# Layer 0 of a four-layer graph network on one core: product evictions to VectorE, beta's row seeded in PSUM, degrees per pair on GpSimd, new orders

**Profile.** How to read it: one execution, slowest core, us unless ns; L and a number is a source line. 1 busy time by engine, 2 the same in 40 slices (tenths; PEclk the granted TensorE clock), 3 DMA queues, 4 the chain that set the end, 5 groups by cost and what they waited for, 6 DMA issues and landing times.

```text
span 2692.3 us, 46039 instructions
## 1 busy us (share of the span) xinstructions
PE 2587.2 (96%) x12770; PEld 2164.0 (80%) x12770; DVE 1915.4 (71%) x4213; ACT 1518.4 (56%) x2827; POOL 1715.4 (64%) x2487
## 2 busy tenths in 40 slices
PE   7988999999989999999999999999999999899999
PEld 6877777777777788888888888888888887788887
DVE  8887877777778866656666666666676767677776
ACT  5555555555555565444454445656666666666665
POOL 6586766766666776333333334777767677877776
PEclk9999999999999999999999999999999999999999
DMA  3111111111111132111111111222222223344443
GB/s 130 53 53 38 43 37 33 37 37 37 37 41 43 37 108 75 42 58 41 58 45 55 49 51 65 93 94 78 93 80 89 78 93 107 122 152 148 137 141 123
DMA packets 146547, 197.41 MB, mean 73 GB/s; under 512 B 55603, under 2 KB 55603, under 8 KB 146486
## 3 DMA queue, kind: packets, MB, share of 16 engines
q1 hardware_dynamic: 138560, 183.55, 21.1%
q10 hardware_dynamic: 7926, 13.13, 1.5%
HBM read 129.52 MB, written 67.11 MB: 73 GB/s over the span
## 4 chain that ended last, share of the span: by engine, by line
PE 86%; DVE 6%; issue 3%; POOL 2%; ACT 2%; DMA 1%; ACTq 0%; POOLq 0%; SPq 0%; DVEq 0%
PE ps L734 25%; PE ps L736 24%; PE ps L735 24%; PE ps L751 6%; PE ps L776 4%; PE ps L754 2%; POOL w_lo L1774 1%; DVE deg L1427 1%; DVE deg L1430 1%; DVE deg L1435 1%; ACT wide L1037 0%; DVE deg L1425 0%; DVE wide L1443 0%; DVE x_res L1509 0%; ACT wide L1040 0%
## 5 line engine op out<-in xcount | busy, mean ns | idle before, releaser
L734 PE MATMUL ps<-w_hi,col_hi 128*128 128x512 f32 x2152 | 861.2, 400 | 5.0 <-DVE w_lo L1366 3.2
L736 PE MATMUL ps<-w_hi,col_lo 128*128 128x512 f32 x2152 | 843.0, 392 | 0.0
L735 PE MATMUL ps<-w_lo,col_hi 128*128 128x512 f32 x2152 | 841.9, 391 | 0.0
L736 PEld LDWEIGHTS ps<-w_hi,col_lo 128*128 128x128 f32 x2152 | 406.1, 189 | 88.9
L734 PEld LDWEIGHTS ps<-w_hi,col_hi 128*128 128x128 f32 x2152 | 407.0, 189 | 85.9 <-DVE col_lo L1366 4.7
L735 PEld LDWEIGHTS ps<-w_lo,col_hi 128*128 128x128 f32 x2152 | 407.5, 189 | 77.8
L734 PE MATMUL ps<-w_hi 128*128 128x512 f32 x736 | 306.1, 416 | 44.2 <-ACT wide L1040 32.1
L1037 ACT ACTIVATE col_hi<-ps 128x512 fp32r<-128x512 f32 x456 | 258.8, 577 | 143.2 <-PE ps L754 90.7
L1774 POOL TENSOR_TENSOR row_lo<-normed,row_hi 128x512 fp32r<-128x512 f32 x160 | 209.8, 1311 | 175.2 <-ACT row_hi L1037 174.4
L736 PE MATMUL ps<-w_hi,w_lo 128*128 128x512 f32 x736 | 295.8, 402 | 0.0
L735 PE MATMUL ps<-w_lo,w_hi 128*128 128x512 f32 x736 | 295.3, 401 | 0.0
(11 more groups left out here) (194 smaller groups left out, 5453.1 us busy)
## 6 DMA issues: line engine op xcount, KB each, us to landing
out<-x_res SPq DMA_DIRECT2D x256, 256.0 KB, 2.0
x_in<-out SPq DMA_DIRECT2D x192, 256.0 KB, 2.8
x_res<-out SPq DMA_DIRECT2D x128, 256.0 KB, 3.4
x_in<-x SPq DMA_DIRECT2D x64, 256.0 KB, 2.6
adj_in<-adj_t SPq DMA_DIRECT2D x96, 64.0 KB, 2.4
raw<-wk ACTq DMA_DIRECT2D x14, 256.0 KB, 3.4
raw<-w ACTq DMA_DIRECT2D x12, 256.0 KB, 2.8
raw<-w_t ACTq DMA_DIRECT2D x10, 256.0 KB, 4.1
```

Source lines behind the costliest of these rows:

```text
L734: nc.tensor.matmul(out_ap, lhs_hi, rhs_hi, start=start, stop=False, **checks)
L735: nc.tensor.matmul(out_ap, lhs_hi, rhs_lo, start=False, stop=False, **checks)
L736: return nc.tensor.matmul(out_ap, lhs_lo, rhs_hi, start=False, stop=stop, **checks)
```

**Starting point.**

- Median of three runs: 2690.61 us (2688.8 to 2691.57)
- Profiled execution: 2694.1 us; span 2692.3 us; mean granted TensorE clock 0.986
- PE busy: 2587.2 us, 96%
- PEld busy: 2164.0 us, 80%
- DVE busy: 1915.4 us, 71%
- ACT busy: 1518.4 us, 56%
- POOL busy: 1715.4 us, 64%
- DMA: 73 GB/s over the span

**Reference program.**

```
def hypergraph_conv(x, adj, W, b):
    H = (adj != 0);  w = adj's first row
    xw = x @ W.T
    Dn = einsum('nce,ne->nc', H, w);  Dn = where(Dn > 0, 1 / Dn, 0)
    Be = H.sum(axis=1);               Be = where(Be > 0, 1 / Be, 0)
    m = Be[:, :, None] * einsum('nce,nch->neh', H, xw)
    return Dn[:, :, None] * einsum('nce,neh->nch', H, m) + b
h = relu(hypergraph_conv(h, adj, W1, b1))      # 512 -> 1024
h = layer_norm(h, gamma, beta)
y = hypergraph_conv(h, adj, W2, b2)            # 1024 -> 512
x = x + (y + h_in)
```

**Modification.**

1. Steps `q1`, `p6` and `s5` go from ACT to DVE, and the instruction is now scalar_tensor_tensor: PSUM times D_OUT plus the bias row `b0a_bc`. POOL's `b11`, `b22`, `b12` go.
2. `seedb`: ACT copies `beta_bc` into bank 1 of the slot; `lina` waits for it and adds onto it. DVE's `residb` goes, and with it M's row sum (ACT) and DM_SUM.
3. `deg` runs once for each pair, when that pair's two degrees are there: ACT takes max(degree, 0), POOL does four operations on 2 columns (add the smallest normal number, power -1, times the positive part, times the inverse). DVE's six go.
4. New lists for groups 0, 1, 2 to 14 and 15. `ENGINE_ORDERS` is empty, so every engine follows the one list. In the prologue, `deg` stands on ACT behind `split_weights(4)` and on POOL behind `split` of tile 3.

```
 # ACT
-                if name == "q1": ... scale_copy(wide[:, 2 * t, 0:F], ps[:, 2 * t, 1, :], deg[:, D_OUT, ...])
-                if name == "p6": ...
-                if name == "s5": ...
+                if name == "deg":
+                    of = slice(2 * t, 2 * t + 2)
+                    act.wait_ge(s0["d_sum"], n(g, 2 * t + 1))
+                    if not first(g):
+                        act.wait_ge(s0["degree"], nd(g, t) - 8)
+                    relu(deg[:, D_POS, of], deg[:, D_SUM, of]).then_inc(s0["d_pos"], 1)
+                if name == "seedb":
+                    if seven(g):
+                        wait_pair0(act, "corners", "c11" if t % 2 else "c21", g, t // 2)
+                    else:
+                        act.wait_ge(s0["corners"], i)
+                    if first(g):
+                        act.wait_ge(s["vec_out"], 1)
+                    copy(ps[:, t, 1, :], beta_bc[:]).then_inc(s0["seedb"], 1)
-                    nc.scalar.activation(adj_hi[:, t, :], ps[:, t, 1, 0:P], ACT.Copy, accum_out=deg[:, M_SUM, t:t + 1])
+                    copy(adj_hi[:, t, :], ps[:, t, 1, 0:P]).then_inc(s0["m_hi"], 1)
 # DVE
+            def scaled(out_ap, in_ap, t, half):
+                return V.scalar_tensor_tensor(out_ap, in_ap, deg[:, D_OUT, t:t + 1], b0a_bc[:, half, :], ALU.mult, ALU.add)
+                if name == "q1":
+                    wait_pair0(dve, "products", "p1", g, t)
+                    wait_pair0(dve, "sums", "s4", g, t)
+                    dve.wait_ge(s0["degree"], nd(g, t))
+                    scaled(wide[:, 2 * t, 0:F], ps[:, 2 * t, 1, :], 2 * t, 0).then_inc(sp2["copied"], 1)
+                if name == "p6": ... scaled(wide[:, 2 * t, F:HID], ps[:, 2 * t, 1, :], 2 * t, 1)
+                if name == "s5": ... scaled(wide[:, 2 * t + 1, F:HID], ps[:, 2 * t, 0, :], 2 * t + 1, 1)
-                if name == "deg": ... six instructions
-                if name == "residb": ...
 # PE
                 if name == "lina":
                     pe.wait_ge(s0["tra_lo"], i)
-                    if seven(g):
-                        wait_pair0(pe, "corners", "c11" if t % 2 else "c21", g, t // 2)
+                    pe.wait_ge(s0["seedb"], i)
-                    linear(1, t, PLACE[0][2], stop=False)
+                    linear(1, t, PLACE[0][2], start=False, stop=False, skip_group_check=True)
 # POOL
-                if name in ("b11", "b22", "b12"): ... tensor_tensor(at, at, b0a_bc[:, half, :], ALU.add)
+                if name == "deg":
+                    if not first(g):
+                        pool.wait_ge(s["final"], n(g, 2 * t + 1) - SLOTS)
+                    pool.wait_ge(s0["d_pos"], g * 2 + (t + 1))
+                    ... D_SAFE = D_POS + tiny; D_INV = D_SAFE ** -1; D_ONE = D_INV * D_POS; D_OUT = D_ONE * D_INV
```

More of the change, by code:

```diff
@@ L40, in order_hyper @@
     return [
[L41 to L50, removed]
+        ("lin1", 0), ("mid", 0), ("adj0", 3), ("lin1", 1), ("mid", 1), ("adj0hi", 3), ("midnorm", 0),
+        ("midnorm", 1), ("resid", 0), ("lin1", 2), ("resid", 1), ("tra", 0), ("seedb", 0), ("lin1", 3), ("mid", 2),
+        ("tra", 1), ("mid", 3), ("resid", 2), ("seedb", 1), ("midnorm", 2), ("trb", 0), ("lina", 0),
+        ("hprep_n", 0), ("lina", 1), ("stats_n", 0), ("hprep_n", 1), ("midnorm", 3), ("tra", 2), ("hprep_n", 2),
+        ("trb", 1), ("tra", 3), ("seedb", 2), ("hprep_n", 3), ("resid", 3), ("seedb", 3), ("linb", 0),
+        ("binc_n", 0), ("binc_n", 1), ("trb", 2), ("binc_n", 2), ("lina", 2), ("stats_n", 1), ("stats_n", 2),
+        ("linb", 1), ("lina", 3), ("stats_n", 3), ("adjb", 0), ("trb", 3), ("norm_n", 0), ("norm_n", 1),
+        ("hyp_n", 0), ("binc_n", 3), ("norm_n", 2), ("linb", 2), ("split_n", 0), ("adjb", 1), ("hyp_n", 1),
+        ("split_n", 1), ("linb", 3), ("split_n", 2), ("adjb", 2), ("hyp_n", 2), ("adj0_n", 0), ("adj0hi_n", 0),
+        ("adjb", 3), ("hyp_n", 3), ("adj0hi_n", 1), ("deg_n", 0), ("adj0_n", 1), ("adj0_n", 2), ("adj0hi_n", 2),
+        ("norm_n", 3), ("deg_n", 1), ("split_n", 3),
     ]
@@ L55, in order_turn @@
     return [
[L56 to L64, removed]
[3 rows of a table removed]
+        ("resid", 0), ("lin1", 0), ("stats_n", 0), ("adj0", 3), ("mid", 0), ("adj0hi", 3), ("hprep_n", 0),
+        ("midnorm", 0), ("lin1", 1), ("mid", 1), ("seedb", 0), ("seedb", 1), ("lin1", 2), ("midnorm", 1),
+        ("hprep_n", 1), ("mid", 2), ("tra", 0), ("midnorm", 2), ("lin1", 3), ("tra", 1), ("lina", 0), ("resid", 1),
+        ("mid", 3), ("tra", 2), ("resid", 2), ("trb", 0), ("norm_n", 0), ("stats_n", 1), ("hprep_n", 2),
+        ("trb", 1), ("resid", 3), ("hprep_n", 3), ("seedb", 2), ("midnorm", 3), ("binc_n", 0), ("lina", 1),
+        ("norm_n", 1), ("binc_n", 1), ("stats_n", 2), ("linb", 0), ("tra", 3), ("lina", 2), ("binc_n", 2),
+        ("trb", 2), ("linb", 1), ("seedb", 3), ("norm_n", 2), ("adjb", 0), ("hyp_n", 0), ("stats_n", 3),
+        ("binc_n", 3), ("split_n", 0), ("linb", 2), ("norm_n", 3), ("lina", 3), ("trb", 3), ("split_n", 1),
+        ("hyp_n", 1), ("adjb", 1), ("adj0hi_n", 0), ("split_n", 2), ("adj0_n", 0), ("adjb", 2), ("linb", 3),
[3 rows of a table added]
     ]
@@ L353, in graph_stack @@
         size_r = sb("size_r", [P, 2, SLOTS], F32R)
-        deg = sb("deg", [P, 8, SLOTS])
-        D_SUM, D_POS, D_ZERO, D_SAFE, D_INV, D_OUT, M_SUM, DM_SUM = range(8)
+        deg = sb("deg", [P, 6, SLOTS])
+        D_SUM, D_POS, D_SAFE, D_INV, D_ONE, D_OUT = range(6)
         score = sb("score", [P, 6, SLOTS])
@@ L1309, in body @@
                             scale_copy(block_at(BETA0 + j), block_at(BETA0 + j), gamma_col[:, j:j + 1]).then_inc(s["scaled"], 1)
-                    if last and (name, t) == ("mid", 3):
+                    if last and (name, t) == ("relu0", 3):
                         for c in range(2):
@@ L1833, in hyper @@
                               sum0_hi[:, 2 * h:2 * h + 2, :]).then_inc(sp2["sum_lo"], 1)
-                if name in ("b11", "b22", "b12"):
-                    row, half = {"b11": (2 * t, 0), "b22": (2 * t + 1, 1), "b12": (2 * t, 1)}[name]
-                    wait_pair0(pool, "corners", name.replace("b", "c"), g, t)
-                    at = wide[:, row, half * F:(half + 1) * F]
-                    Q.tensor_tensor(at, at, b0a_bc[:, half, :], ALU.add).then_inc(s0["biased"], 1)
+                if name == "deg":
+                    of = slice(2 * t, 2 * t + 2)
+                    if not first(g):
+                        pool.wait_ge(s["final"], n(g, 2 * t + 1) - SLOTS)
+                    pool.wait_ge(s0["d_pos"], g * 2 + (t + 1))
+                    Q.tensor_tensor(deg[:, D_SAFE, of], deg[:, D_POS, of], tiny.to_broadcast([P, 2]), ALU.add
+                                    ).then_inc(s0["degree"], 1)
+                    pool.wait_ge(s0["degree"], nd(g, t) - 3)
+                    Q.tensor_tensor(deg[:, D_INV, of], deg[:, D_SAFE, of], minus_one.to_broadcast([P, 2]), ALU.pow
+                                    ).then_inc(s0["degree"], 1)
+                    pool.wait_ge(s0["degree"], nd(g, t) - 2)
+                    Q.tensor_tensor(deg[:, D_ONE, of], deg[:, D_INV, of], deg[:, D_POS, of], ALU.mult
+                                    ).then_inc(s0["degree"], 1)
+                    pool.wait_ge(s0["degree"], nd(g, t) - 1)
+                    Q.tensor_tensor(deg[:, D_OUT, of], deg[:, D_ONE, of], deg[:, D_INV, of], ALU.mult
+                                    ).then_inc(s0["degree"], 1)
                 if name == "mid":
```

148 lines of the change are left out of this document (47 added, 101 removed), and 30 rows, old and new, of the table LEAK.

**Estimate beforehand.** PE bounds the kernel, with time to win only in layer 0: 104.8 us of idle and clock + 1.75 prologue - 14 x 1.0 - 0.6 = 92, from 2690.6 to 2599, said as 2600; range 2584 to 2648.

**After the run.** Run time went down by 3.6%.

The changed kernel takes 2593.1 us (median of 4 runs, 2591.9 to 2593.6) against 2689.7 us for the kernel before on the same chip (median of 4, 2685.1 to 2691.6). The ratio is 0.964, with a 95% interval of 0.963 to 0.966: 96.6 us faster. The prediction was 2600, with a range of 2584 to 2648.

A forecast was written before the change was run, and what follows sets the result against it.

The forecast's parts named there:

- idle time charged per group: New idle time of PE from late hand-overs in layer 0: 1.0 us in each of 14 groups, ends 0 and 3.2.
- the clock's rounding: Uncertainty of the 104.8 us to be won, from the rounded clock: 3.9 us either way (789 us times 0.005).
- Floor: PE's loop period in layer 0 without gaps and at full clock: 52.3 us, against 59.35 before.
- Clock: PE's loss at the lower clock level in layer 0, 9.5 and 24.0 us in two stretches, taken as wholly gone.
- Place A: `adj0:2` waits for DVE's result into `x_res` behind `sums0`, 30.4 us in 13 waits; 0.7 to spare after the change.
- Rival 1: `sums0` is blocked again by POOL, 35 to 57 us given back: 2635 to 2657; 0.3 with what lies between.
- The hand-over of `p6:1`: DVE's step behind `mid0` and `mid1`: ends about 30.3 against 29.9, so 0.4 us late for PE.
- the walk: PE put at full speed through the new list: five hand-overs have 0.7 us or less to spare, one is late.
- Seed in the first group: In group 0 the seed waits for the beta row DVE copies behind `lin1:3`: 0 to 2 us once, 0.6 taken.
- Prologue: PE's wait for a low part that DVE makes behind its degree instructions goes: 1.75 us.
- place B: p6 waits for ACT's scaled copy of p1 behind DVE's six degree instructions, 32.1 us in 13 waits; chain leaves the path.
- exchange of near equals: Evictions moved to DVE: six times per group ACT loses 0.69 us and DVE gets 0.75.

**Why the prediction was right, and which steps were not.**

- **The bound and the size.** PE sets the time, layer 0 alone has something to win, and what can be won is idle time plus the lower clock level: this held. By spans the gain is 2692.3 - 2591.5 = 100.8 us against 92 predicted.
- **Of the rest of 8.8 us, about half is the idle time charged per group.** I charged 1.0 us and 14.0 in all. Once a period 0.42 was left (5.5 / 13), and with the first groups' other gaps 9.3 us (747.10 - 737.79), so 4.7 too much. Two smaller terms were left out. PE was idle for 1.7 us between 928 and 984 us, behind the two stretches that I added up (73.0 - 71.3). And ahead of 138.9 us its idle time fell from 16.9 to 14.7 us and its clock rose from 0.99 to 1.00, where I had 1.75 less 0.6. What remains is within the 3.9 of the clock's rounding.
- **Floor.** 52.3 plus 1.0 was expected, 52.76 measured. That 52.3 could be reached isn't shown: without the gap the period stayed at 52.8.
- **Clock.** The whole term was taken as gone; the clock is 1.00. That a gap of 1 us or less isn't followed by the lower level held for each of the thirteen gaps of 0.38 to 0.45 us.
- **Place A and `sums0`.** 0.7 to spare predicted, 0.6 measured. Rival 1 didn't come, though the instructions it named are blocked (0.78 and 1.03): the blocked time fits into VectorE's waits for PE.
- **The hand-over of `p6:1`,** 0.4 late in the walk, is 0.41 late.
- **Degrees on POOL.** 1.1 us predicted; the four take 400.06 to 401.58, 1.5 us. The power of two columns is 0.70 us. It was hidden.
- **VectorE's sum.** 42.4 us a period predicted, 39.5 measured. ACT's 30.4 came to 29.8 and POOL's 35.0 to 35.1. On VectorE 2.5 of the 2.9 are work that stands less beside POOL: four small columns of `binc_w` (1.14 us before, 0.17 now) and the two `sums0` (58.8 / 10 before, 47.6 / 11 now).
- **Seed in the first group.** I charged 0.6. PE has one new gap there of 1.25 us, but it waits for a low part of the weights from POOL, there at 49.18. The seed was ready at 49.07, only 0.1 us before it, so a charge of this size wasn't far off.
- **Prologue.** The wait of 1.75 us is gone.
- **Wrong in the reasons: two places with a price each.** The sum came from the floor, and that was sound. The story ahead of it, place A 30 us and place B 32, each won by its own edit, was not: on the kernel before each edit alone, and both together, gave -10, +8 and +11 us. Undone from the changed kernel the same edits cost 28 and 54. So the time came out by the floor and by the walk of the whole new order. That the gaps would close only with all parts together wasn't foreseen.
- **Wrong in weight: the evictions.** Taken as an exchange of near equals, they cost 123 us when undone with the lists fitted to it, more than the other two together. By the timeline above, what they bring isn't VectorE's 0.75 for ACT's 0.69, but that three hand-overs (VectorE to POOL's bias to ACT's relu, and PE to ACT's queue behind that relu) become one.

The costs of undoing add up to 205 us (28 + 54 + 123), over twice the gain of 96.6; taken by the ratios to the kernel before they are 30, 56 and 119. The parts aren't terms of a sum. The picture that fits all runs is a ring of hand-overs that runs once a period through all engines and is as slow as its slowest link; it is a reading of the runs, not a measurement.

**What to carry to other kernels.**

When several engines hand work round once per period, take what can be won from the floor of the bounding engine, but don't book it to the gaps that the profile shows: here the next link was just as late, and one repair alone gave 10 us or cost 8. Before an engine is blamed for a chain of tiny instructions, look at what its neighbour runs in the same microseconds. And when an eviction moves, count the queues between the product and its reader as well as its duration.
